# First keys by high halves first, value weights split in four chunks on ScalarE and VectorE

## The diff under test

The first keys run, for each chunk, all four high x high products as soon as both high halves are there, then low x high, then high x low. The value weights are loaded in four chunks; ScalarE makes each chunk's high half and VectorE, not GpSimd, its low half. The first two value groups of the first quarter write banks 6 and 7, so wait for no eviction, and they leave the round of banks 0 to 3. TensorE runs value groups 0, 1 and 2, then the first two turns, group 3, and the other three turns. Two small biases are loaded ahead of x. The remaining edits only renumber semaphore counts.

```diff
-        GROUPS = [("xk", 0, m) for m in range(KC)] + [("xv", 0, p) for p in range(4)]
+        GROUPS = [("xk", 0, m) for m in range(KC)] + [("xv", 0, 2), ("xv", 0, 3)]
         GROUPS += [("xq", h, m) for h in range(2) for m in range(KC)]
...
         GROUPS += [("fk", 0, m) for m in range(1, KC)] + [("fk", 1, m) for m in range(KC)]
-        BANK = {g: i % 4 for i, g in enumerate(GROUPS)}
+        BANK = {g: i % 4 for i, g in enumerate(GROUPS)} | {("xv", 0, 0): 6, ("xv", 0, 1): 7}
         T_FORM = ("xk", "xq", "aq", "ak", "fq", "fk")
         T_GROUPS = [g for g in GROUPS if g[0] in T_FORM]
-        N_GROUPS = [g for g in GROUPS if g[0] not in T_FORM]
+        N_GROUPS = [("xv", 0, 0), ("xv", 0, 1)] + [g for g in GROUPS if g[0] not in T_FORM]
         FFN_MM = len(N_GROUPS)
...
-            i = GROUPS.index(group)
+            i = GROUPS.index(group) if group in GROUPS else 0
             if i >= 4:
...
                 sp.dma_start(c_stage[:, c, :], ctx_tail_d[0, :, c, :]).then_inc(sem[f"c0_in{c}"], 16)
-            sp.dma_start(w1_stage[:], w_d[1]).then_inc(sem["w1_in"], 16)
+            for c in range(KC):
+                sp.dma_start(w1_stage[:, c, :], w_d[1, :, c, :]).then_inc(sem[f"w1_in{c}"], 16)
+            sp.dma_start(bias_col[:], bias_col_d).then_inc(sem["bias_in"], 16)
+            sp.dma_start(head_on[:], head_on_d).then_inc(sem["bias_in"], 16)
             for t in range(NT):
 ...
             sp.dma_start(ident[:], ident_d).then_inc(sem["ident_in"], 16)
-            sp.dma_start(bias_col[:], bias_col_d).then_inc(sem["bias_in"], 16)
-            sp.dma_start(head_on[:], head_on_d).then_inc(sem["bias_in"], 16)
             load_w(2)
...
                     pe.wait_ge(sem["w0_lo_done"], KC)
+                elif W_AT[w] == 1:
+                    pe.wait_ge(sem["w1_lo_done"], KC)
                 else:
-                    pe.wait_ge(sem["w_lo_done"], W_AT[w])
+                    pe.wait_ge(sem["w_lo_done"], W_AT[w] - 1)
                 return W_SLOT[W_AT[w]]
...
+                out, cut = [bank[BANK["xk", 0, m]][:] for m in range(KC)], [slice(m * P, (m + 1) * P) for m in range(KC)]
                 for c in range(KC):
+                    pe.wait_ge(sem["w0_hi_done"], c + 1)
+                    pe.wait_ge(sem["c0_hi_done"], c + 1)
+                    for m in range(KC):
+                        pe.matmul(out[m], w_hi[:, 0, c, cut[m]], c_hi[:, 0, c, :], start=(c == 0), stop=False)
                     pe.wait_ge(sem["w0_lo_done"], c + 1)
+                    for m in range(KC):
+                        pe.matmul(out[m], w_lo[:, 0, c, cut[m]], c_hi[:, 0, c, :], start=False, stop=False)
                     pe.wait_ge(sem["c0_lo_done"], c + 1)
                     for m in range(KC):
-                        out, ms = bank[BANK["xk", 0, m]][:], slice(m * P, (m + 1) * P)
-                        pe.matmul(out, w_hi[:, 0, c, ms], c_hi[:, 0, c, :], start=(c == 0), stop=False)
-                        pe.matmul(out, w_hi[:, 0, c, ms], c_lo[:, 0, c, :], start=False, stop=False)
-                        mm = pe.matmul(out, w_lo[:, 0, c, ms], c_hi[:, 0, c, :], start=False, stop=(c == KC - 1))
+                        mm = pe.matmul(out[m], w_hi[:, 0, c, cut[m]], c_lo[:, 0, c, :], start=False, stop=(c == KC - 1))
                         if c == KC - 1:
...
                     pe.wait_ge(sem["o_dve"], n)
+                else:
+                    out_of_bank(pe, ("xv", 0, 1))
                 for g in range(KC):
...
                 first_keys()
                 pe.wait_ge(sem["ident_in"], 16)
                 values(0, 0)
+                values(0, 1)
+                values(0, 2)
                 turn(0, 0)
                 turn(0, 1)
-                values(0, 1)
+                values(0, 3)
                 turn(0, 2)
                 turn(0, 3)
-                values(0, 2)
                 turn(0, 4)
-                values(0, 3)
                 for m in range(KC):
...
+            def value_weight():
+                for c in range(KC):
+                    act.wait_ge(sem[f"w1_in{c}"], 16)
+                    act.activation(w_hi[:, 1, c, :], w1_stage[:, c, :], ACT.Copy).then_inc(sem["w1_hi_done"], 1)
+
             def first_weight(c):
...
                     act.activation(c_hi[:, 0, c, :], c_stage[:, c, :], ACT.Copy).then_inc(sem["c0_hi_done"], 1)
-                split_w("xv")
+                value_weight()
                 act.wait_ge(sem["bias_in"], 32)
...
                     pool.tensor_tensor(c_lo[:, 0, c, :], c_stage[:, c, :], c_hi[:, 0, c, :].bitcast(F32), ALU.subtract).then_inc(sem["c0_lo_done"], 1)
-                split_w("xv")
                 inv_std(0, slice(0, 4))
...
                 dve.tensor_tensor(w_lo[:, 0, c, :], w_stage[:, c, :], w_hi[:, 0, c, :].bitcast(F32), ALU.subtract).then_inc(sem["w0_lo_done"], 1)
+            for c in range(KC):
+                dve.wait_ge(sem["w1_hi_done"], c + 1)
+                dve.tensor_tensor(w_lo[:, 1, c, :], w1_stage[:, c, :], w_hi[:, 1, c, :].bitcast(F32), ALU.subtract).then_inc(sem["w1_lo_done"], 1)
             for t in range(4):
 ...
             scale(0, 0)
```

More of the change, by code:

```diff
@@ L178, in perceiver_kernel @@
             w0_in0 w0_in1 w0_in2 w0_in3 c0_in0 c0_in1 c0_in2 c0_in3 w0_hi_done w0_lo_done c0_hi_done c0_lo_done
-            w1_in e_in w_in w_hi_done w_lo_done c_in c_hi_done c_lo_done g_hi pow_set stats_done aggr_done eps_done
+            w1_in0 w1_in1 w1_in2 w1_in3 w1_hi_done w1_lo_done e_in w_in w_hi_done w_lo_done c_in c_hi_done c_lo_done g_hi pow_set stats_done aggr_done eps_done
             rstd_done xn_done tr_done xt_hi_done xt_lo_done t_mm t_ev n_mm n_ev
@@ L202, in staged @@
         def staged(n):
-            if n == 1:
-                return w1_stage, sem["w1_in"], 16
             if n in STAGE_2:
@@ L290, in load_w @@
                 else:
-                    sp.wait_ge(sem["w_lo_done"], n - 2 if n > STAGE_2[0] else n - 1)
+                    sp.wait_ge(sem["w_lo_done"], n - 3 if n > STAGE_2[0] else n - 2)
                 stage, loaded, _ = staged(n)
@@ L574, in _ @@
                 kx, vx, qx = (W_SLOT[W_AT[w]] for w in ("xk", "xv", "xq"))
-                pe.wait_ge(sem["w_lo_done"], W_AT["xq"])
+                pe.wait_ge(sem["w_lo_done"], W_AT["xq"] - 1)
                 pe.wait_ge(sem["w0_lo_done"], KC)
+                pe.wait_ge(sem["w1_lo_done"], KC)
                 pe.wait_ge(sem["xt_lo_done"], NT)
@@ L1065, in _ @@
                     if i in (NR - 4, NR - 2):
-                        act.wait_ge(sem["w_lo_done"], W_AT["ex", E - 1])
+                        act.wait_ge(sem["w_lo_done"], W_AT["ex", E - 1] - 1)
                         act.wait_ge(sem["place_mm"], 1)
@@ L1099, in split_w @@
                 n = W_AT[w]
-                pool.wait_ge(sem["w_hi_done"], n)
+                pool.wait_ge(sem["w_hi_done"], n - 1)
                 k = W_SLOT[n]
```

## The program it belongs to

```python
x = x + xattn(layernorm(x), ctx, ctx, mask, Wq, bq, Wk, bk, Wv, bv, Wo, bo)   # 16 heads of 32, softmax over keys
x = x + attn(layernorm(x), Wq, bq, Wk, bk, Wv, bv)                            # one head of 512
x = x + ffn(layernorm(x), W_qkv, b_qkv, W_gate, b_gate, W_experts, b_experts) # attention + top 2 of 8 experts
# x: (32, 32, 512); ctx: (32, 257, 512); all float32
```

## Baseline

| What | us |
|---|---|
| time, median of 3 runs (487.02 to 498.61) | 496.57 |
| the profiled execution: its time, its span | 492.8, 491.0 |
| TensorE busy in the span | 449.6 (92%) |
| first keys, 48 products without a gap | 8.22 to 19.37 |
| value weights: high half (ScalarE) | 15.06 to 16.98 |
| value weights: low half (GpSimd) | 17.06 to 21.62 |
| first key eviction (ScalarE) starts | 21.09 |
| first two turns (8 matmuls) | 26.28 to 27.31 |
| first query group starts | 38.08 |

### Profiler output for the unedited kernel

One profiled execution on the slowest core, in us unless ns is written; L12 is line 12 of the kernel. 1 busy time (PEld: TensorE's weight loads), 2 busy tenths in 40 slices (PEclk: granted clock), 3 DMA queues, 4 the chain that ended last, 5 costly groups with the idle time before them and its releaser, 6 DMA issues.

```text
span 491.0 us, 12285 instructions
## 1 busy us (share of the span) xinstructions
PE 449.6 (92%) x5372; PEld 361.5 (74%) x5372; DVE 246.2 (50%) x453; ACT 164.3 (33%) x235; POOL 199.6 (41%) x144
## 2 busy tenths in 40 slices
PE   6799999879999897799999989999899999998891
PEld 3678888758777785688888747888788888777671
DVE  3486572592372498414113684247134443557477
ACT  4343243115224232423242012332333344637610
POOL 3543015215025127436033131303478777235880
PEclk9899999979989998699999998999999999999895
DMA  7922004000002002220202212023566988231554
GB/s 226 403 107 86 1 3 171 5 3 1 3 3 87 3 3 87 64 87 0 87 7 94 95 66 85 2 85 129 175 214 247 292 312 269 98 108 45 153 152 136
DMA packets 17003, 51.50 MB, mean 105 GB/s; under 512 B 2832, under 2 KB 3248, under 8 KB 14256
## 3 DMA queue, kind: packets, MB, share of 16 engines
q1 hardware_dynamic: 13744, 40.15, 23.1%
q0 software_dynamic: 3200, 10.49, 6.9%
HBM read 40.14 MB, written 10.49 MB: 103 GB/s over the span
## 4 chain that ended last, share of the span: by engine, by line
PE 75%; DVE 9%; issue 7%; POOL 5%; SPq 2%; DMA 2%; ACT 1%; POOLq 0%; ACTq 0%; DVEq 0%
PE bank L389 21%; PE bank L391 20%; PE bank L390 20%; PE bank L474 3%; PE bank L431 2%; PE bank L502 2%; PE bank L764 2%; POOL back L1225 2%; DMA head_on<-head_on_dram 2%; PE bank L487 1%; DVE x L1319 1%; SPq L308 1%; DVE s_rows L1373 1%; POOL f_p L1204 1%; PE bank L665 1%
## 5 line engine op out<-in xcount | busy, mean ns | idle before, releaser
L1103 POOL TENSOR_TENSOR w_lo<-w_stage,w_hi 128x2048 fp32r<-128x2048 f32 x14 | 64.6, 4616 | 67.1 <-ACT w_hi L821 67.0
L389 PE MATMUL bank<-xt_hi,w_hi 128*128 128x512 f32 x160 | 64.6, 404 | 1.9 <-DVE xt_lo L1293 1.9
L390 PE MATMUL bank<-xt_lo,w_hi 128*128 128x512 f32 x160 | 63.0, 394 | 0.0
L391 PE MATMUL bank<-xt_hi,w_lo 128*128 128x512 f32 x160 | 63.0, 394 | 0.0
L1732 DVE TENSOR_TENSOR gt_lo<-bank,gt_hi 128x512 fp32r<-128x512 f32 x24 | 16.5, 691 | 50.1 <-ACT gt_hi L1059 50.1
L389 PE MATMUL bank<-w_hi,xt_hi 128*128 128x512 f32 x96 | 41.4, 432 | 0.0
L389 PE MATMUL bank<-w_hi,gt_hi 128*128 128x512 f32 x96 | 39.8, 415 | 1.3 <-DVE gt_lo L1732 1.3
L1123 POOL TENSOR_TENSOR p_rows<-p_rows,row_inv 128x512 f32<-128x512 f32 x16 | 16.7, 1044 | 58.2 <-DVE row_inv L1382 58.2
L391 PE MATMUL bank<-w_hi,xt_lo 128*128 128x512 f32 x96 | 38.8, 404 | 0.0
L390 PE MATMUL bank<-w_lo,xt_hi 128*128 128x512 f32 x96 | 38.5, 401 | 0.0
L391 PE MATMUL bank<-w_hi,gt_lo 128*128 128x512 f32 x96 | 37.8, 393 | 0.0
(11 more groups left out here) (183 smaller groups left out, 950.2 us busy)
## 6 DMA issues: line engine op xcount, KB each, us to landing
w_stage<-weights_dram SPq DMA_DIRECT2D x14, 1024.0 KB, 5.0
y_rows_dram<-y_rows SPq DMA_DIRECT2D x24, 256.0 KB, 4.1
c_stage<-ctx_tail_dram SPq DMA_DIRECT2D x3, 1024.0 KB, 5.6
e_stage<-weights_dram SPq DMA_DIRECT2D x3, 1024.0 KB, 5.0
x<-x_in_dram SPq DMA_DIRECT2D x8, 256.0 KB, 7.7
xn_rows_dram<-xn SPq DMA_DIRECT2D x8, 256.0 KB, 2.0
b_exp<-b_experts_dram SPq DMA_DIRECT2D x8, 256.0 KB, 6.0
out_dram<-x SPq DMA_DIRECT2D x8, 256.0 KB, 2.6
```

Of the source, the lines that this page charges most:

```text
L389: pe.matmul(out, l_hi(c), r_hi(c), start=(c == 0), stop=False)
L390: pe.matmul(out, l_hi(c), r_lo(c), start=False, stop=False)
L391: mm = pe.matmul(out, l_lo(c), r_hi(c), start=False, stop=(c == KC - 1))
L1103: pool.tensor_tensor(w_lo[:, k], stage[:], w_hi[:, k].bitcast(F32), ALU.subtract).then_inc(sem["w_lo_done"], 1)
```

## Timing with the edit

The kernel now needs 1.1% more time.

The changed kernel took 496.72 us (median of 12 runs, 492.37 to 499.99), the kernel before 492.99 us beside it (12 runs, 487.02 to 498.61). The ratio is 1.0111, with a 95% interval of 1.0073 to 1.0148: slower by about 1%. Every ratio here leaves out disturbed runs (five of the twelve of the kernel before, one of the changed kernel), so this one is somewhat larger than the quotient of the two medians over all runs, 496.72 / 492.99 = 1.0076. The profiled execution has a span of 494.9 us, against 491.0.

A forecast was written before the change was run, and what follows sets the result against it. TensorE, fed late until the first query projection, then busy nearly without a break, bounds the kernel. A 1.0 us gain at the values is lost again: queries start at 38.5 against 38.08 us. Predicted 497.0 us, from 489.0 to 500.5.

The forecast's parts named there:

- Multiplying the high halves of the first keys first gains nothing: First keys: no gain, as the warming products keep TensorE until 8.29 us and the keys then ran without a gap.
- The values of the first quarter start about 1 us sooner: First value group: starts near 20.9 us instead of 21.92, waiting for the identity at 20.7; a gain of 1.0 us.
- Three groups ahead of the first turns push them back: First turns of x: three value groups of 2.7 us each ahead, not one, so turns end near 29.8, not 27.
- The sum for the first queries: Start of the first query projection: 29.8 + 0.6 + 1.9 + 4.7 = 37.0, then 1.5 more: 38.5 us, against 38.08.
- a fixed chain: After the first turns: query weight splits (ScalarE 1.92, GpSimd 4.59), fifth tile, value eviction, low half; TensorE waits about 4 us.
- VectorE's normalising stretches until GpSimd's operation ends: Fifth tile of x, before the first queries: normalising took 2.99 us instead of 0.5, ending with GpSimd's operation.
- A fall of the clock: Strongest way to slower: half clock in both TensorE waits, costing some 3 us more, 500.5 us in all, within 2%.
- The prediction had the end move by as much as the start of the queries: Whole kernel: TensorE is busy nearly without a break from the first query projection, so the end moves with that start.

## Review

### Why the prediction held, and where its sum was short

The main cause of the slowdown is the new order of TensorE's program, which puts three value groups instead of one ahead of the first turns of x. With the old order put back into the changed kernel the time was that of the kernel before (ratio 0.9991, 0.9949 to 1.0032); with the new order alone in the kernel before it was 1.0126 (1.0067 to 1.0185). The prediction, 497.0 us within a range of 489.0 to 500.5 and a change of less than 2%, held with 496.72 us. That its 497.0 came out so close is luck: it stood on 496.57 us, the median of the first three runs of the kernel before, and all twelve gave 492.99. It expected no change that can be seen, 0.4 us at the first query group; the loss was 3.7 us by the medians and about 1% by the ratio (1.0111, 1.0073 to 1.0148), which is clear of the noise.

- *Multiplying the high halves of the first keys first gains nothing.* Right. The warming products hold TensorE until 8.3 us in both traces, and the first keys end at 19.37 and 19.40 us. They had no gaps to close.
- *The values of the first quarter start about 1 us sooner, held only by the identity that TensorE needs for the turns.* The mechanism was right, the size wrong. The value weights are ready at 18.04 us, as VectorE's last chunk shows, but the values start at 22.17 us, 0.25 us later than before. The step that failed is the landing time: the identity was taken to land at 20.7 us as before. Its issue moved from 12.4 to 15.4 us behind more queue entries, it landed at 22.2 us, and the first tiles of x reached VectorE at 19.22 instead of 17.77 us. These times differ from trace to trace: in two other runs with the changed loads the identity landed at 21.4 and 21.5 us, in another with the old loads at 21.2 us. So it lands later by 0.2 to 1.5 us, and the expected gain of 1 us shrinks or is gone. With the identity loaded ahead of x the values started at 18.97 us. The sum also left out that the values' first products then run at a lowered clock, as they already did before (0.68 of full clock from 20 to 25 us; 0.72 after).
- *Three groups ahead of the first turns push them back.* Right, and more than predicted: these turns end at 33.09 us, not at 29.8, against 27.31 before. Of these 5.78 us, two value groups of 2.72 us are 5.44, and the later start 0.25. The 3.29 us by which 29.8 fell short are the later start (22.17 instead of 20.9), 1.8 us of value groups at a lowered clock (9.89 us for three, not 8.1), and 0.2 at the turns. The sum for the first queries, 38.5 against 41.70 us, fell short by as much.
- *Behind the turns comes a fixed chain: evicting two turned tiles, ScalarE's split of the query weights, GpSimd's low half, the fifth tile, an eviction, a low half; TensorE waits about 4 us for it.* Right; the wait was 3.78 us. Predicted 38.5 - 29.8 = 8.7 us from turns to queries, measured 41.70 - 33.09 = 8.61. Before, this distance was 10.77 us, and two more value groups filled it. So 5.78 us later at the turns became 3.62 at the first query group. With ScalarE's split of the query weights put ahead of its evictions of turned tiles, TensorE's wait fell from 3.78 to 1.43 + 0.54 us.
- *VectorE's normalising stretches until GpSimd's operation ends.* The traces agree: 2.89 us, ending 0.28 us behind GpSimd; 0.54 us when GpSimd had finished before. The seventh tile shows it again in the changed kernel: 4.57 us from 44.42 us, ending 0.28 us behind GpSimd's operation of 44.13 to 48.71 us. The Trainium skill, page "SBUF — State Buffer", section "Who interferes with whom", says that VectorE in a two-port mode, which an operation of a tensor with scalars can enter, and GpSimd exclude each other for a whole instruction. That fits these rows; the mode itself is not seen in them.
- *A fall of the clock was named only as the way to a slower end, some 3 us, 500.5 in all* (497.0 and 3 are 500.0). It happened. After the idle 3.78 us the granted clock was 0.50 from 40 to 45 us (1.2 of 2.4 GHz), and the first query group took 4.90 us, not 2.72: 2.18 us more. The Trainium skill, page "TensorE: Matmul & The Clock Gate", section "What's actually happening", likewise has an idle TensorE fall to half rate; the trace agrees. This should have been a term of the main sum: a wait of almost 4 us was forecast there.

So the loss is 3.62 + 2.18 = 5.80 us where the sixth turn starts, and the first scores start 5.8 us later too. The prediction had the end move by as much as the start of the queries; the clock made it more than that start, and only from the sixth turn on, up to about 94 us, does the delay stay as it is. At the first low half of the attention outputs, at 94.30 us before, it was 5.81 us. In the other runs too the delay there was, to 0.02 us, what it had been at the sixth turn: -0.29 us with the old order put back, 1.27 with the identity loaded early, 2.34 with the query weights split early, 5.95 with the new order alone.

The spans differ by 3.9 us only, but they do not price the change. With the old order put back, the last such low half started at 195.4 us instead of 200.2 and the span was 494.0 us instead of 491.0, though the start was as before: behind 100 us single traces differ by 3 to 5 us. What moves them there was not tried and stays open.

### What to carry to other kernels

Before moving work forward into a wait, look at what that work covered where it stood: here the value groups had hidden the chain from the turned tiles to the query weights, and once they were spent the chain lay bare. When one wait of an instruction is removed, look for the next thing it waits for, and price it at its new place in the load queue. A forecast idle time of some microseconds on TensorE should carry the half-clock products behind it in the same sum: here 3.78 us of waiting cost 2.18 us more in the product group behind it.

### What was not expected of the hardware

In the changed kernel with TensorE's old order put back, the clock fell while TensorE was already back at work. It had been idle for 1.81 us until 21.41 us. Its second to fifth products started 0.23 us apart, from 21.75 to 22.44 us, and from 22.77 us they started 0.43 us apart, until 25.75 us:

```profile
21.75 0.39 PE L389 MATMUL bank<-w_lo,c_hi 128*128 128x512 f32 x1
21.98 0.40 PE L390 MATMUL bank<-w_hi,c_lo 128*128 128x512 f32 x1
22.21 0.39 PE L388 MATMUL bank<-w_hi,c_hi 128*128 128x512 f32 x1
22.44 0.53 PE L389 MATMUL bank<-w_lo,c_hi 128*128 128x512 f32 x1
22.77 0.63 PE L390 MATMUL bank<-w_hi,c_lo 128*128 128x512 f32 x1
23.19 0.63 PE L388 MATMUL bank<-w_hi,c_hi 128*128 128x512 f32 x1
```

The granted clock was 0.75 from 20 to 25 us and 0.90 from 25 to 30 us. So the slow stretch can begin after the wait that goes ahead of it. Later in the same run an idle 1.30 us before the fifth turn was followed by products 0.23 us apart, at a granted clock of 1.00. Where the query weights were split early, TensorE waited 1.43 us, ran the fifth turn in 0.66 us (1.12 us at half clock in the changed kernel), waited another 0.54 us, and from 39.34 us its products started 0.43 us apart. So a fall can also follow two short waits with a turn at full pace between them.
